# Low halves of the first expert's weights and the table of homes, each one step later

### Which function is being tuned?

```python
x = x + tanh(g_xattn[0]) * _wkv(time_decay, time_first, layernorm(x), ctx_2048)   # 16 x 256 x 512
xn = layernorm(x).reshape(4096, 512)
# shared MLP: 512 -> 2 x 1408 -> 512
shared = (silu(gate) * up) @ shared_w_down          # gate, up = split(xn @ shared_w_up_gate)
# routed: top 2 of 8 experts, at most 1280 rows each, 512 -> 2 x 352 -> 512
logits = xn @ router; topk_logits, sel = top_k(logits, 2); cw = softmax(topk_logits)
buf = zeros((E, C, d)).at[e_flat, safe_pos].set(xn[tok], mode='drop')
h = silu(gate) * up                                 # gate, up = split(buf @ w_up_gate)
out_buf = h @ w_down
x = x + tanh(g_ffn[0]) * (routed + shared)
```

### Which lines change?

The low half of a chunk is written by VectorE in the step after the one in which ScalarE writes the high half, and the load that reuses its staging buffer is asked for one step later too. In unit 15 the two small products of `place_homes` move from step 5 to step 6, and the reading of them from step 6 to step 7.

```diff
-EARLY_LOAD_AT = {((v, m + 1) if m + 1 < JT else (v + 1, 0)): q + 2 for q, (v, m) in enumerate(EARLY_SLOTS) if q + 2 < WCH}
+EARLY_LO_AT = {(v + (m + 1) // JT, (m + 1) % JT): q for q, (v, m) in enumerate(EARLY_SLOTS)}
+EARLY_LOAD_AT = {(v + (m + 2) // JT, (m + 2) % JT): q + 2 for q, (v, m) in enumerate(EARLY_SLOTS) if q + 2 < WCH}
...
-                            if u.v == UNITS - 1 and s == 5:
+                            if u.v == UNITS - 1 and s == 6:
                                 place_homes()
...
-                        if u.v == UNITS - 1 and s == 6:
+                        if u.v == UNITS - 1 and s == 7:
                             place_experts()
...
             def early_lo(v, m):
-                if (v, m) in EARLY_AT:
-                    weights_lo(0, EARLY_AT[v, m])
+                if (v, m) in EARLY_LO_AT:
+                    weights_lo(0, EARLY_LO_AT[v, m])
```

### What did one profiled run look like?

How to read it: one execution, slowest core, us unless ns; L and a number is a source line. 1 busy time by engine, 2 the same in 40 slices (tenths; PEclk the granted TensorE clock), 3 DMA queues, 4 the chain that set the end, 5 groups by cost and what they waited for, 6 DMA issues and landing times.

```text
span 1229.3 us, 26044 instructions
## 1 busy us (share of the span) xinstructions
PE 1153.9 (94%) x8284; PEld 805.0 (65%) x8284; DVE 705.1 (57%) x1385; ACT 489.3 (40%) x901; POOL 632.7 (51%) x754
## 2 busy tenths in 40 slices
PE   1487999999999999999999989999999999999998
PEld 1375777777777777777777767566666666666653
DVE  5776887787787787787887866222232222222112
ACT  5664453353353343443444344233333333333220
POOL 7886557357457456456457543344444444444320
PEclk9987999999999999999999989999999999999999
DMA  8465334333343333343443323989999999998739
GB/s 233 105 173 140 86 67 93 90 72 91 84 88 75 80 86 81 74 91 80 102 100 71 61 64 65 213 170 180 171 170 174 175 171 165 180 163 135 127 52 318
DMA packets 295942, 150.98 MB, mean 123 GB/s; under 512 B 236061, under 2 KB 260661, under 8 KB 295712
## 3 DMA queue, kind: packets, MB, share of 16 engines
q1 hardware_dynamic: 276960, 112.24, 40.3%
q0 software_dynamic: 18048, 37.47, 17.4%
q10 hardware_dynamic: 832, 0.02, 0.0%
HBM read 77.17 MB, written 52.31 MB: 105 GB/s over the span
## 4 chain that ended last, share of the span: by engine, by line
PE 82%; DVE 6%; issue 3%; DMA 2%; ACT 1%; POOL 1%; SPq 1%; DVEq 0%; POOLq 0%; ACTq 0%
PE PU L1074 30%; PE PU L1182 16%; PE PD L1107 13%; PE PD L1203 11%; PE PL L1182 5%; PE PR L1193 2%; DMA xT<-wkv 1%; PE PR L1217 1%; PE PT L1217 1%; PE PD L1217 1%; DVE wkv L1332 1%; PE PT L998 1%; DVE wkv L1349 1%; DVE srng L1367 1%; DMA k_d<-wkv 0%
## 5 line engine op out<-in xcount | busy, mean ns | idle before, releaser
L1074 PE MATMUL PU<-xT,wreg 128*128 128x256 f16 x4224 | 506.2, 276 | 3.5 <-DVE srng L1367 1.7
L1074 PEld LDWEIGHTS PU<-xT,wreg 128*128 128x128 f16 x4224 | 415.5, 99 | 85.2 <-issue 4.6
L803 POOL DMA_INDIRECT moe_d<-wkv,acc x71 | 112.1, 1578 | 216.8 <-ACT wkv L978 214.4
L1182 PE MATMUL PU<-acc,wkv 128*128 x1284 | 214.5, 312 | 0.0
L1107 PE MATMUL PD<-wreg,hreg 128*128 128x512 f16 x858 | 206.5, 379 | 0.3 <-issue 0.3
L1182 PEld LDWEIGHTS PU<-acc,wkv 128*128 128x128 f16 x1284 | 125.2, 98 | 69.3
L1604 DVE TENSOR_TENSOR wkv<-PR,wkv 128x384 f16<-128x384 f32 x71 | 39.6, 558 | 208.0 <-ACT wkv L972 154.5
L884 ACT ACTIVATE srng<-PU 128x256 f32<-128x256 f32 x176 | 66.9, 380 | 216.5 <-PE PU L1074 188.7
L1203 PE MATMUL PD<-acc,wkv 128*128 (+1 forms) x639 | 149.6, 379 | 1.5 <-DVE wkv L1604 1.5
L684 POOL TENSOR_TENSOR hreg<-srng,hreg 128x256 f16<-128x256 f32 x165 | 119.4, 728 | 43.2 <-ACT hreg L900 42.3
L1107 PEld LDWEIGHTS PD<-wreg,hreg 128*128 128x128 f16 x858 | 83.8, 98 | 74.1 <-issue 0.9
(11 more groups left out here) (178 smaller groups left out, 1340.4 us busy)
## 6 DMA issues: line engine op xcount, KB each, us to landing
wreg<-in_L_ffn_w_up_gate SPq DMA_DIRECT2D x48, 176.0 KB
acc<-in_x SPq DMA_DIRECT2D x32, 256.0 KB, 3.3
xhl_d<-wkv SPq DMA_DIRECT2D x32, 256.0 KB, 2.4
wkv<-in_ctx SPq DMA_DIRECT2D x112, 64.0 KB, 2.5
k_d<-wkv SPq DMA_DIRECT2D x28, 256.0 KB
wkv<-k_d SPq DMA_DIRECT2D x112, 64.0 KB
moe_d<-acc SPq DMA_DIRECT2D x13, 512.0 KB
out<-moe_d SPq DMA_DIRECT2D x2, 3328.0 KB, 21.0
```

The source lines that it names most:

```text
L803: pool.indirect_dma_start(out=moe_d, out_offset=bass.IndirectOffsetOnAxis(ap=didx[:, t:t + 1], axis=0), in_=ostage[t % 3], in_offset=None, ...
L1074: mm = pe.matmul(PU[r][:, gu * UN:(gu + 1) * UN], sU[:, m, gu, a, kt, :], xT[:, u.par, b, kt, :], start=(kt == 0 and a + b == 0), stop=(kt ...
L1182: mm = pe.matmul(up_set[t % 2][gu][:, 0:I], xgT[:, t % 4, a, kt, :], weights(h, ((gu * 2 + b) * KT + kt) * I, P, I), start=(kt == 0 and a ...
```

### What were the times without the change?

| What | Value |
|---|---|
| Time, median of 3 (lowest, highest) | 1225.95 us (1223.76, 1226.49) |
| Profiled execution: time, span | 1231.09 us, 1229.3 us |
| TensorE, VectorE, ScalarE, GpSimd busy | 94%, 57%, 40%, 51% of the span |
| Chain that ended last, by engine | TensorE 82%, VectorE 6% |
| 540 to 585 us: TensorE busy, granted clock | 44.45 of 45 us, 1.00 |
| 674 to 722 us: TensorE busy, granted clock | 42.64 of 48 us, 0.93 |
| 722 to 766 us: TensorE busy, granted clock | 38.99 of 44 us, 0.96 |

### What was predicted before the run?

TensorE was taken as almost alone the chain, so its lost waits come off the end: about 1 us (quotient), about 2 us (transposed tokens) and 2.1 us (table of homes), about 5 us together, giving 1221 us, between 1216 and 1226 us.

### What happened to the run time?

The kernel needs nearly the same time, 0.44% less.

| What | Before | After |
|---|---|---|
| Time, median | 1225.55 us (6 runs) | 1220.05 us (6 runs, 1218.76 to 1221.70) |
| Ratio after to before, 95% interval | | 0.9956 (0.9944 to 0.9969) |
| Profiled execution: time, span | 1231.09 us, 1229.3 us | 1220.04 us, 1218.3 us |

What follows compares the result with a forecast made beforehand.

Steps and rivals of the forecast that it cites:

- three places: Between 540 and 790 us TensorE waited 10.2 us: transposed tokens 5.7, quotient of the scan 2.4, comparison for place_homes 2.1 us.
- the term of 2 us for the router's wait: Transposed tokens ahead of the router's products: a low half moved behind add_y shortens the 4.3 us wait by about 2 us.
- the term of 2.1 us for the table of homes: Products of place_homes: asked for one up-projection, 2.62 us, later, which covers TensorE's wait of 2.1 us for the comparison.
- The wait for the quotient of the recurrence in unit 13: TensorE's 2.4 us wait for the quotient of the scan: about 1 us comes off.
- a low half of about 0.5 us takes its place: Ahead of add_y, in the 4.3 us wait's chain: the 2.66 us low half gives way to one of about 0.5 us.
- The way to no gain: Strongest rival: TensorE waits as long at other places, time stays about 1226 us; chance of within 0.2%: 0.21.
- The second part: Of the rival: the slow conversion stays in the chain of the split into halves; no separate size or chance.
- The first part: Of the rival: last low half stands behind unit 14's slot arithmetic, ahead of the hidden product freeing a PSUM buffer; no separate size.

### Why was the prediction right, and where it was not?

**The time.** Forecast was 1221 us, between 1216 and 1226, by 5 us less waiting of TensorE at three places; measured were 1220.05 us. The sum was about right, but in part by luck: the term of 2 us for the router's wait gave nothing, the term of 2.1 us for the table of homes gave 3.4 us, and 1.4 us came off a wait that the forecast did not have.

**The main cause.** TensorE led through units 13 to 15 and stood still where VectorE was late for it; the change takes away VectorE's lateness at three of these places. The largest one is the table of homes, where TensorE waited 2.1 us for a comparison by VectorE: with only its products and their reading one step later, the kernel took 1222.39 us against 1225.75 us. The rest belongs to the low halves, for which VectorE had waited until ScalarE had written the high halves: with only them one step later it took 1222.62 us. Both together gave 5.5 us.

**The table of homes, forecast 2.1 us.** Right in mechanism, too small in size. One up-projection lies between now, and the wait of 2.1 us is gone. The forecast left out what the wait did to the clock: after it TensorE ran at a granted clock of 0.65 and then 0.93 for 8 us, worth 1.7 us. Alone, this half measured 3.4 us.

**The wait for the quotient of the recurrence in unit 13, forecast about 1 us.** Right. Before, VectorE waited 4.93 us in one piece for ScalarE's high half at the start of unit 13, and only then came `hidden` and `add_y` (the product of a step, and the addition of the recurrence to the input); now the low half stands behind both. TensorE's wait there is gone. It was 1.5 us in the profiled execution of before and 0.8 us in the run in which only the table of homes came later, whose unit 13 has the same program; unit 13 took 46.3 and 45.4 us in those two, and 44.4 us after the change.

**The router's wait of 4.3 us for transposed tokens, forecast 2 us less.** Wrong: it grew to 5.1 us. The forecast saw a low half of 2.66 us ahead of `add_y` in the chain that TensorE waited for, and moved it behind. The step that failed was "a low half of about 0.5 us takes its place". The forecast took the 2.66 us for a property of the one low half that had it; it belonged to the moment. At the start of unit 14, GpSimd runs three tensor operations in a row, and the low half that comes there, reading two tensors from SBUF, ends just behind them. The change put another low half into that moment: 3.01 us instead of its usual 0.5 us. With that one moved a step further it took 0.52 us, the wait fell to 2.9 us, and the time to 1217.90 us. So the expected 2 us were there to be had, and the change left them where they were. Of the 0.8 us by which the wait grew, 0.6 us is the split of the tile into halves further down the same chain, which took 1.64 us instead of 1.01 us, again beside a GpSimd operation. The Trainium skill's page "SBUF — State Buffer", section "Who interferes with whom", says that a VectorE instruction with two SBUF inputs contends with a GpSimd instruction that reads SBUF, while one with at most one SBUF input outside the two-port modes does not. The traces agree on both: 3.01 us against 0.52 us for the low half, and 0.72 us beside GpSimd and 0.73 us away from it for `add_y`, whose other input is in PSUM.

**What the forecast did not have: the last tile's transposed tokens.** They cost TensorE 1.4 us in unit 14 before and nothing after. VectorE had waited 3.52 us there for a high half, ahead of the splitting of the last tile into halves. That about made up for the term that failed, which is luck. It also hangs on TensorE's being late: in the run with one more low half moved, where TensorE came there 1.7 us sooner, 1.5 us of this wait were back.

**The way to no gain.** The forecast's rival was that the last low half, now behind the slot arithmetic of unit 14, delays the `hidden` that frees a PSUM buffer, and that the slow conversion stays in the chain of the split into halves. The second part came true for the router's wait, with another low half in the slow one's place, but the gains at the other places stood. The first part is not shown: TensorE's wait for that `hidden` was 1.5 us before and 1.8 us after, but 1.4 us with the low halves alone moved, where the order is the same.

### What carries over to other kernels?

Where an engine that works in order waits for another engine's result in the middle of its program, put what uses the result one step later, behind work whose inputs are already there; what counts is not the engine's own idle time (21 us here) but the few waits of the leading engine that hang on it (about 3 us). Price a wait of TensorE with the clock behind it: read the granted clock in the stretch after the wait, too. And when one instruction of a group takes five times as long as its fellows, look at what the neighbour engine does in that moment before assuming that the time moves along with the instruction.

### What did the runs show of the hardware?

A VectorE operation with two SBUF tensors stayed blocked through three GpSimd operations in a row: in the changed kernel a low half began at 688.10 us, GpSimd's began at 688.04, 688.67 and 689.67 us, and the low half ended at 691.11 us, 0.4 us after the last of them, where the same form takes 0.5 us. It did not come in between two of them, and GpSimd's operations were no longer for it (0.69, 1.05 and 1.05 us against 0.68, 1.04 and 1.04 us with the low half moved away).

Two other operations with two SBUF tensors bear this out. In the kernel before, VectorE and then GpSimd:

```profile
694.95 2.75 DVE L1575 SCALAR_TENSOR_TENSOR acc<-acc 128x512 f16<-128x512 f32 x1
...
704.22 1.01 DVE L1349 TENSOR_TENSOR wkv<-wkv 128x512 f16<-128x512 f32 x1
```

```profile
696.10 1.04 POOL L649 TENSOR_TENSOR wkv<-wkv,e 128x512 f32<-128x512 f32 x1
...
703.50 1.18 POOL L656 TENSOR_TENSOR wkv<-wkv 128x512 f32<-128x512 f32 x1 [1.24 <-DVE wkv L1308]
```

And in the changed kernel:

```profile
697.76 1.64 DVE L1350 TENSOR_TENSOR wkv<-wkv 128x512 f16<-128x512 f32 x1
```

```profile
697.67 1.18 POOL L657 TENSOR_TENSOR wkv<-wkv 128x512 f32<-128x512 f32 x1 [1.91 <-DVE wkv L1309]
```

The low half of the kernel before (2.75 us, 0.69 us elsewhere) ended 0.56 us after the third of GpSimd's operations. The split into halves (0.68 us elsewhere) took 1.01 us or 1.64 us by when GpSimd's operation had begun, and ended 0.55 us after it both times.

The granted clock did not follow the length of TensorE's wait alone. After a wait of 2.1 us in unit 15 of the kernel before it was 0.65 over the next 4 us; in the run with the eighth low half moved, it was 1.00 over the 3.5 us behind a wait of 2.9 us in unit 14, while after 5.1 us at the same place in the changed kernel it was 0.50 over 3.5 us, the level of 1.2 GHz. What else decided it was not tried.
